# Attention and routed feed-forward on one core: three heads' maxima ahead in place of four, shifts one step later, queries normalised by ScalarE

**Trace summary.** The page is one execution under the profiler, slowest core; times in us unless marked ns, Lnnn a source line. Parts: engine busy times, 40 slices in busy tenths (PEclk is TensorE's granted clock), DMA queues, the critical chain, the costliest instruction groups (busy, mean ns, idle before and its releaser), DMA issues.

```text
span 1827.6 us, 39032 instructions
## 1 busy us (share of the span) xinstructions
PE 1708.8 (94%) x8920; PEld 995.3 (54%) x8921; DVE 1180.8 (65%) x2340; ACT 1008.7 (55%) x1938; POOL 437.4 (24%) x814
## 2 busy tenths in 40 slices
PE   3999999999999999999966999999998999999997
PEld 0333333333333333333325888888887888888885
DVE  7999998999999999998822434343443434344342
ACT  1687887878877877787762333333332333333332
POOL 2244444444444444444230000000000000000000
PEclk9899999999999999999997999999999999999999
DMA  7668677686786786776756211111115412122121
GB/s 122 114 139 163 147 148 146 142 155 151 143 166 138 148 166 137 150 161 141 195 173 249 103 46 46 35 46 37 44 46 213 177 60 69 52 63 69 52 69 35
DMA packets 179556, 212.81 MB, mean 116 GB/s; under 512 B 17408, under 2 KB 132096, under 8 KB 177984
## 3 DMA queue, kind: packets, MB, share of 16 engines
q1 hardware_dynamic: 174240, 195.23, 45.9%
q0 software_dynamic: 5280, 17.11, 2.8%
HBM read 102.11 MB, written 59.57 MB: 88 GB/s over the span
## 4 chain that ended last, share of the span: by engine, by line
PE 69%; DMA 12%; SPq 9%; issue 4%; DVE 2%; ACT 2%; POOL 1%; POOLq 0%; DVEq 0%; ACTq 0%
PE v_bank L864 21%; PE o_bank L913 20%; DMA qst<-qparts 8%; PE v_bank L743 7%; PE o_bank L771 7%; PE a_bank L757 7%; SPq L330 4%; PE a_bank L732 4%; SPq L343 3%; PE v_bank L732 3%; DMA sorted_rows<-row,slot 2%; DMA x_res<-in_x 1%; ACT probs L605 1%; DVE max_head L962 1%; SPq L336 0%
## 5 line engine op out<-in xcount | busy, mean ns | idle before, releaser
L605 ACT ACTIVATE probs<-a_bank 128x512 f32<-128x512 f32 x1024 | 533.4, 604 | 139.8 <-PE a_bank L757 138.9
L743 PE MATMUL v_bank<-kst,qst 96*128 (+1 forms) x1024 | 400.0, 394 | 63.9 <-DMA qst<-qparts 38.1
L913 PE MATMUL o_bank<-down_sb,act_t 128*128 x1584 | 412.0, 402 | 2.1 <-issue 2.1
L864 PE MATMUL v_bank<-up_sb,f_lnt 128*128 x1584 | 402.0, 403 | 4.1 <-issue 2.2
L757 PE MATMUL a_bank<-qst,kst 98*128 (+1 forms) x1024 | 391.8, 386 | 4.0 <-ACT probs L605 3.7
L864 PEld LDWEIGHTS v_bank<-up_sb,f_lnt 128*128 128x128 f32 x1584 | 294.0, 190 | 74.9 <-issue 9.3
L962 DVE TENSOR_REDUCE maxes<-v_bank 128x1 f32<-128x512 f32 x512 | 325.0, 676 | 2.5 <-PE v_bank L743 2.3
L962 DVE TENSOR_REDUCE max_head<-v_bank 128x1 f32<-128x512 f32 x512 | 318.7, 677 | 8.1 <-PE v_bank L743 7.7
L913 PEld LDWEIGHTS o_bank<-down_sb,act_t 128*128 128x128 f32 x1584 | 288.0, 188 | 63.0 <-issue 3.0
L771 PE MATMUL o_bank<-probs,vt 128*32 128x512 f32 x2048 | 275.5, 610 | 0.0
L1093 DVE TENSOR_TENSOR leaky<-v_bank,half_h 128x512 f32<-128x512 f32 x132 | 91.4, 692 | 253.7 <-ACT half_h L706 253.7
(11 more groups left out here) (99 smaller groups left out, 1368.4 us busy)
## 6 DMA issues: line engine op xcount, KB each, us to landing
kst<-kparts SPq DMA_DIRECT2D x192, 128.0 KB
qst<-qparts SPq DMA_DIRECT2D x192, 128.0 KB, 6.7
rows_in<-sorted_rows SPq DMA_DIRECT2D x66, 258.0 KB, 2.7
down_sb<-down_t SPq DMA_DIRECT2D x8, 2048.0 KB, 13.6
partial<-y_out SPq DMA_DIRECT2D x33, 256.0 KB, 2.9
part_in<-partial SPq DMA_DIRECT2D x33, 256.0 KB, 3.3
c_in<-in_ctx SPq DMA_DIRECT2D x32, 256.0 KB, 5.3
x_in<-in_x SPq DMA_DIRECT2D x32, 256.0 KB
```

What stands on the lines that cost most here:

```text
L605: nc.scalar.activation(probs[:, q % 4, hh, :], a_slot(it, s, hh)[0][:, :], ACT.Exp, scale=SCALE).then_inc(a_read, 1)
L743: nc.tensor.matmul(bank[:, :], qst[0:KR, b % RING, h, j * P:(j + 1) * P], kst[0:KR, b % RING, h, :], start=True, stop=True).then_inc(v_fil ...
L864: last = nc.tensor.matmul(h_bank[hs % 2][:, :], f_lnt[:, a, k, :], up_sb[:, expert, w, k, hs * 512:(hs + 1) * 512], start=(k == 0 and (a, ...
L913: last = nc.tensor.matmul(y_bank[:, :], act_t[:, a, k, :], down_sb[:, place, w, k, :], start=(k == 0 and (a, w) == PRODUCTS[0]), stop=(k = ...
```

**Timings so far.**

| what | before |
|---|---|
| median of the timed runs | 1827.93 us |
| span of the profiled execution | 1827.6 us |
| TensorE, VectorE, ScalarE, GpSimd busy in 300 to 700 us (400 us) | 382.81, 372.77, 320.68, 179.12 us |
| granted clock of TensorE in 300 to 700 us | 0.99 of 2.4 GHz |
| DMA share in 300 to 700 us | 0.73 |
| the 32 copies `maxes<-max_head`, one an iteration | first at 38.5 us, last at 902.5 us |
| the same copies, shortest / median / longest | 175 / 872 / 991 ns |
| eight of the query instructions (L976), shortest / median / longest | 953 / 1805 / 1832 ns |

**Computes.**

```python
def xattn(q, k, v):                      # q: layernorm(x), k = v: context; 32 batches
    b, d, m = q.shape                    # 32, 128, 512
    c, h = v.shape[1], 8
    qh = q.reshape(b * h, d // h, m)     # 16 rows per head
    kh = k.reshape(b * h, d // h, -1)
    vh = v.reshape(b * h, c // h, -1)
    qk = einsum('bdm,bdn->bmn', qh, kh) / sqrt(d // h)
    return einsum('bmn,bcn->bcm', softmax(qk, axis=-1), vh).reshape(b, c, m)

x = x + xattn(layernorm(x), ctx, ctx)
# feed-forward on layernorm(x): two experts (hidden 2048), argmax routing,
# h = x @ w_fc.T;  a = square(where(h >= 0, h, 0.5 * h));  out = (a @ w_proj.T) * top_weight
x = x + ffn(layernorm(x))
```

**Patch.** LEAD is 3 in place of 4, so that scores of the heads 0 to 2 only run ahead of their batch, and the first score of a new batch comes in step 5 in place of step 4. The transpose of the maxima and the shifts made from them move from step 4 to step 5, on every engine. The normalised queries `qf` are no longer made by VectorE as (x - mean) * rstd in step 5, but by ScalarE in its step 5 as x * rstd + bias, with the bias -mean * rstd made by one new GpSimd instruction. The copy of the carried maxima becomes a maximum over an added axis of length one.

```diff
--- before.py
+++ after.py
@@ -38,7 +38,7 @@
     HC = HH // P
     HI, LO = 0, 1
     ROW = M + 4
-    LEAD = 4
+    LEAD = 3
     SPLIT = 6
     KR = SPLIT * DH
     EPS = 1e-5
@@ -124,6 +124,7 @@
         mv1 = sb("mv1", [P, 2], F32)
         ve1 = sb("ve1", [P, 1], F32)
         rstd1 = sb("rstd1", [P, 1], F32)
+        bias1 = sb("bias1", [P, 1], F32)
         stats2 = sb("stats2", [P, 6], F32)
         ve2 = sb("ve2", [P, 1], F32)
         to_one = sb("to_one", [P, 1], BF16)
@@ -185,8 +186,8 @@
 
         k1_done, krest_done, k2_done, k3_done = (sem(n) for n in ("k1_done", "krest_done", "k2_done", "k3_done"))
         q1_done, qrest_done, q2_done, q3_done = (sem(n) for n in ("q1_done", "qrest_done", "q2_done", "q3_done"))
-        stats1_done, mv1_done, ve1_done, rstd1_done, q_done = (
-            sem(n) for n in ("stats1_done", "mv1_done", "ve1_done", "rstd1_done", "q_done"))
+        stats1_done, mv1_done, ve1_done, rstd1_done, bias1_done, q_done = (
+            sem(n) for n in ("stats1_done", "mv1_done", "ve1_done", "rstd1_done", "bias1_done", "q_done"))
         k_stacked, q_stacked = sem("k_stacked"), sem("q_stacked")
 
         v_filled, v_read = sem("v_filled"), sem("v_read")
@@ -247,7 +248,7 @@
 
 
         MORE = NCH
-        V_ORDER = [(s, j) for s in range(NQ) for j in range(NCH + (s in (0, 2, 4, 6)))]
+        V_ORDER = [(s, j) for s in range(NQ) for j in range(NCH + (s in (0, 2, 5, 6)))]
         A_ORDER = [(s, j) for s in range(NQ) for j in range(GH + (s in (1, 3, 5, 6)))]
 
         def quad(it, s):
@@ -255,7 +256,7 @@
             return (it, s + 1) if s < NQ - 1 else (it + 1, 0)
 
         def v_exists(it, s, j):
-            return has(score_head(it, s)[0]) if j < MORE else has(it + {0: -1, 2: -1, 4: 1, 6: 0}[s])
+            return has(score_head(it, s)[0]) if j < MORE else has(it + {0: -1, 2: -1, 5: 1, 6: 0}[s])
 
         def a_exists(it, s, j):
             return has(quad(it, s)[0]) if j < MORE else has(it + {1: 0, 3: 0, 5: 3, 6: -1}[s])
@@ -540,6 +541,11 @@
                     wait(pool, k2_done, b)
                     pool.tensor_tensor(krest[:, :], c_in[:, :], kparts[:, 0, :], ALU.subtract).then_inc(krest_done, 1)
                     power(rstd1[:, :], mv1[:, 1:2], ve1, mv1_done, ve1_done, rstd1_done, b)
+                    pool.wait_ge(rstd1_done, b + 1)
+                    wait(pool, q_done, b)
+                    settled(pool)
+                    pool.tensor_scalar(bias1[:, :], mv1[:, 0:1], rstd1[:, 0:1], -1.0, ALU.mult,
+                                       ALU.mult).then_inc(bias1_done, 1)
                 if has(it - 1):
                     power(row[:, M + 1:M + 2], row[:, M + 1:M + 2], ve2, mv2_done, ve2_done, rstd2_done, it - 1)
                 if has(it):
@@ -550,7 +556,7 @@
                     pool.tensor_tensor(kparts[:, 2, :], krest[:, :], kparts[:, 1, :], ALU.subtract).then_inc(k3_done, 1)
                 if has(it + 1):
 
-                    pool.wait_ge(v_read, v_through(it, 4, MORE))
+                    pool.wait_ge(v_read, v_through(it, 5, MORE))
                     wait(pool, c_stacked, 32 * (it + 1))
                     settled(pool)
                     pool.tensor_copy(cparts[:, 1, :], crest[:, :]).then_inc(c2_done, 1)
@@ -640,6 +646,13 @@
                     if s == 4 and has(b):
                         sc.wait_ge(krest_done, b + 1)
                         nc.scalar.activation(kparts[:, 1, :], krest[:, :], ACT.Copy).then_inc(k2_done, 1)
+                    if s == 5 and has(b):
+
+                        sc.wait_ge(bias1_done, b + 1)
+                        sc.wait_ge(x_loaded, 16 * (b + 1))
+                        wait(sc, qrest_done, b)
+                        nc.scalar.activation(qf[:, :], x_in[:, :], ACT.Identity, bias=bias1[:, 0:1],
+                                             scale=rstd1[:, 0:1]).then_inc(q_done, 1)
                     if s == 6 and has(b):
                         sc.wait_ge(q_done, b + 1)
                         wait(sc, q_stacked, 16 * SPLIT * b)
@@ -807,9 +820,9 @@
                     for k in range(NCH):
                         last = nc.tensor.transpose(bank[:, k * P:(k + 1) * P], o_norm[:, k, :], ident[:, :])
                     last.then_inc(v_filled, 1)
-                if s == 4:
-
-                    pe.wait_ge(v_read, v_through(it, 3, NCH - 1))
+                if s == 5:
+
+                    pe.wait_ge(v_read, v_through(it, 4, NCH - 1))
                     pe.wait_ge(head_copied, it + 2)
                     nc.tensor.transpose(bank[0:H * NCH, 0:P], maxes[:, :], ident[:, :]).then_inc(v_filled, 1)
                 if s == 6:
@@ -967,14 +980,6 @@
                     dve.wait_ge(x_loaded, 16 * (b + 1))
                     nc.vector.bn_stats(stats1[:, :], x_in[:, :]).then_inc(stats1_done, 1)
 
-            def queries(b):
-                if has(b):
-                    dve.wait_ge(rstd1_done, b + 1)
-
-                    wait(dve, q1_done, b)
-                    wait(dve, qrest_done, b)
-                    nc.vector.tensor_scalar(qf[:, :], x_in[:, :], mv1[:, 0:1], rstd1[:, 0:1], ALU.subtract,
-                                            ALU.mult).then_inc(q_done, 1)
 
             def step(it):
                 b, r = it + 3, it - 1
@@ -983,16 +988,16 @@
                         if (s, j) == (0, 0) and has(it + 1):
 
                             dve.wait_ge(v_read, v_through(it - 1, 7, NCH - 1))
-                            nc.vector.tensor_copy(maxes[:, 0:LEAD * NCH], max_head[:, :]).then_inc(head_copied, 1)
+                            nc.vector.reduce_max(maxes[:, 0:LEAD * NCH], max_head[:, :].unsqueeze(2),
+                                                 AX.X).then_inc(head_copied, 1)
                         if (s, j) == (1, 1):
                             input_stats(b)
                         if (s, j) == (5, 2):
-                            queries(b)
                             if isinstance(it, int) and it == -3:
                                 nc.vector.memset(kst[KR:KR + 2, :, :, :], 1.0).then_inc(v_const, 1)
                         if (s, j) == (1, 2) and has(b):
                             dve.wait_ge(stats1_done, b + 1)
-                            wait(dve, ve1_done, b)
+                            wait(dve, bias1_done, b)
                             settled(dve)
                             nc.vector.bn_aggr(mv1[:, :], stats1[:, :]).then_inc(mv1_done, 1)
                         if (s, j) == (3, 1) and has(r):
@@ -1015,7 +1020,7 @@
                             wait(dve, slot_done, r)
                             nc.vector.tensor_scalar(to_one[:, :], row[:, M + 2:M + 3], 0.0, None,
                                                     ALU.is_gt).then_inc(one_done, 1)
-                        if (s, j) == (4, 0) and has(it + 1):
+                        if (s, j) == (5, 0) and has(it + 1):
 
                             dve.wait_ge(head_copied, it + 2)
                         if v_exists(it, s, j):
@@ -1029,17 +1034,17 @@
                         wait(dve, scattered, 16 * r)
                         nc.vector.tensor_tensor(row[:, 0:M], v_slot(it, 2, MORE)[0][:, :], x_res[:, :],
                                                 ALU.add).then_inc(v_read, 1)
-                    if s == 4 and has(it + 1):
+                    if s == 5 and has(it + 1):
                         shifts(it, it + 1)
                     if s == 6 and has(it):
                         norm(it, s, it, 0)
 
             def shifts(it, b):
 
-                dve.wait_ge(v_filled, v_through(it, 4, MORE))
+                dve.wait_ge(v_filled, v_through(it, 5, MORE))
 
                 wait(dve, c_stacked, 32 * b)
-                top = v_slot(it, 4, MORE)[0][0:H * NCH, 0:P]
+                top = v_slot(it, 5, MORE)[0][0:H * NCH, 0:P]
                 nc.vector.tensor_scalar(cparts[:, 0, :], top, -1.0, None, ALU.mult).then_inc(c1_done, 1)
                 dve.wait_ge(c1_done, b + 1)
                 nc.vector.scalar_tensor_tensor(out=crest[:, :], in0=top, scalar=-1.0, in1=cparts[:, 0, :],
```

**Outcome.** The kernel now needs 2.5% more time.

The changed kernel takes 1869.03 us, the median of 4 runs (1863.75 to 1878.03), against 1827.7 us of the kernel before (median of 4 runs; the 1827.93 us above is of three of them). The ratio is 1.0248, with a 95% interval from 1.0215 to 1.0281: slower by 41 us, where the forecast was 29 us faster.

What follows compares the result with a forecast made beforehand. The prediction took VectorE and TensorE, both nearly full in the attention stage, as the bound. 1.4 us freed, less 0.3 us for shifts and 0.2 us for the scatter, made 0.9 us over 32 iterations, 29 us: 1799 us, range 1775 to 1820 us.

Steps and rivals of the forecast that it cites:

- the late shifts: Attention, step 7: shifts starting a step later still needed there; 0.3 us of new wait an iteration, not 1.4.
- 2.4 us less was forecast: VectorE, attention: queries 1.65 us and perhaps 0.75 us of the copy removed, together 2.4 us an iteration.
- VectorE's fullness: Attention: VectorE busy 372.8 of 400 us, about 26.0 us an iteration; would need 23.6 us and no longer pace.
- 0.8 us an iteration of TensorE's busy time: TensorE, attention: busy time should lose some 0.8 us of stretched waiting on VectorE's banks.
- the scatter's wait: VectorE, before overwriting the row: the scatter's latency does not shrink, so its wait grows by 0.2 us.
- The stacked queries: TensorE, new batch: first score a step, 3.3 us, later should end 0.6 us an iteration of waiting.
- The way to the other side: Attention: shifts' chain keeps 5.1 us, TensorE stands 1.5 us, scatter takes 0.4 us more; 0.5 us lost, 1844 us.
- TensorE's own length of an iteration: Attention: TensorE's own order of instructions, with the gaps left out, put at 25.8 us by timeline distances.
- The forecast gain of 1.4 us before its deductions: Attention, each iteration: 0.6 us of query waiting and 0.8 us of TensorE busy time freed, before 0.3 and 0.2 us given back.

**Why the prediction was wrong.**

**What made the kernel slower.** The shifts (the row maxima, transposed and negated, that are added to the scores before the exponential) stand in the fixed order of two other issuers. On GpSimd the second weight split comes behind the shifts' cast, and on the DMA queue its stores, the loads of context and x, and the stacking of the next keys come behind the shifts' two DMAs. The move by one step held all of them up, and the key parts, `x_in` and `x_res` came late to ScalarE and VectorE: in 400 us ScalarE waited 29.8 us for the key stacking (before 1.6 us), VectorE 23.5 and 18.0 us for the two loads (before it did not wait for them), and TensorE 20.0 us before its shifted products (before 0.3 us). The loop from one transpose of the maxima to the next, through split, stores, loads, stacking and ScalarE's key part, has one step more in its last leg; that leg grew by 2.0 us in the mean, the two others did not grow, and an iteration went from 27.87 to 29.06 us.

Shown from both sides: in the kernel before, with its heads and shifts untouched, one wait that holds the second weight split back until VectorE has read the last maximum of step 5 gave 1878.15 us against 1823.12 us; in the changed kernel, with its shifts as late as they are, the split ahead of the cast and the two stores ahead of the shifts' DMAs gave 1780.03 us against 1817.52 us of the kernel before, with 26.42 us an iteration and none of those waits. The move alone gave 1873.79 us against 1823.12 us, and the change without the move 1823.2 us. How much of the delay GpSimd's order makes and how much the DMA queue's was not separated.

**The step that failed.** The prediction priced the late shifts by their own chain, from the transpose to the landing of the second row against the start of step 7, at 0.3 us of new wait an iteration. That chain was judged well: step 7's first shifted product came 3.74 us after the transpose, as foreseen, the first shift DMA was issued 0.89 us after it in place of 1.87 us, and the product started 0.75 us after the transposes just ahead of it, 0.50 us before the change, with no wait for the shifts in the profile. The failure is what the prediction put at nothing without a reason: what is queued behind the shifts on GpSimd and on the DMA queue. It cost more than all that the change gained: an iteration came out 1.19 us longer. The rows to see it were there before: three of 14 key parts had already waited for the stacking, 1.6 us in all. The loop had about a microsecond to spare, not a step of 3.3 us.

**What VectorE was freed of.** The query instruction of 1.65 us left VectorE, and the carried maxima took 166 ns in place of 872 ns. VectorE's busy time fell from 26.0 us an iteration to 333.18 / 400 x 29.06 = 24.2 us, and with these two edits alone to 346.61 / 400 x 27.65 = 24.0 us; 2.4 us less was forecast, so the size was nearly right. But the prediction took VectorE's fullness for what paced the kernel, and counted 0.8 us an iteration of TensorE's busy time for it. With the two edits alone that busy time fell by 0.3 us (382.81 / 400 x 27.87 = 26.7 us to 381.20 / 400 x 27.65 = 26.4 us), and the kernel took 1823.2 us against 1823.12 us: in that kernel the whole term was worth nothing. Of the 26 us in 400 that VectorE was freed of, 4.4 us became a longer wait for the scatter and most of the rest short waits for TensorE's results. The forecast that the scatter's wait would grow by 0.2 us an iteration came out there (19.1 to 23.5 us in 400, 0.3 us an iteration); in the changed kernel VectorE waited for `x_res` before the same instruction. When GpSimd also issued the scatter earlier, TensorE and VectorE waited for queries and `x_res`, and the time was 1819.61 us against 1817.52 us. Which of the transfers closes the loop first in which iteration was not separated, so why the two edits alone gave nothing stays in part open.

The 1.65 us were in large part no work either. In the ten iterations of the kernel before that start between 300 and 560 us, each query instruction ended 0.27 to 0.29 us after a weight split of GpSimd that ran beside it. With the move alone, where the split comes later, VectorE's same instruction took 0.54 us in the mean. So the move by itself had freed VectorE of 1.1 us an iteration there (the copy of the carried maxima took 0.3 us longer, 1.17 us in the median), and the kernel was slower all the same.

**The stacked queries.** That a first score one step later would end TensorE's wait for them was right. It was 8.7 us in 400 us before, and it is gone from the stretch. It was worth less than what the other side of the same move cost.

**The way to the other side** that the prediction named was shifts whose chain keeps its 5.1 us and a longer wait for the scatter, 0.5 us an iteration lost, 1844 us. The measured loss was over twice that, 1.19 us, and came by another road; neither of the two conditions was met.

**TensorE's own length of an iteration** was put at 25.8 us. With almost nothing to wait for it took 26.42 us, 398.54 of 400 us busy (the stores ahead of the shifts). The forecast gain of 1.4 us before its deductions, 27.87 - 1.4 = 26.47 us, was within reach, then, but it was made up otherwise: of the 1.45 us gained in that kernel, some 1.1 us were waits that ended, not 0.6 us, and some 0.35 us were busy time, not 0.8 us. That the total came out so near is luck.

**What to carry to other kernels.**

When an instruction moves by a step, list what stands behind it in the order of each engine and each DMA queue that takes part, GpSimd and SyncE too; the wait it brings there is paid by transfers that have nothing to do with it. Look for loops from one iteration into the next. Any such loop adds up to the length of the iteration; it sets the pace where each of its instructions waits for the one ahead of it in the loop, and a small wait inside it, here 1.6 us in 400, says that little is left to spare. Mind the order in the other direction too: with the two stores ahead of the small shift transfers the kernel took 1780.03 us, with a 256 KB load ahead of them as well 1846.25 us, since they then landed after 3.3 us in place of 1.9 us. A full engine is a pacer only if the time follows when work is taken from it, and here, with that done alone, it did not. The fastest kernel has both that and the mended order; whether the order alone would be as fast was not run.

**What the runs showed of the hardware.**

**A copy and a maximum over one element.** A copy of 16 columns on VectorE took 872 ns in the median and 175 ns at the shortest. The timeline of the kernel before, VectorE and then GpSimd:

```profile
508.08 0.88 DVE L986 COPY maxes<-max_head 128x16 f32<-128x16 f32 x1
```

```profile
507.77 1.16 POOL L566 TENSOR_TENSOR qparts<-qrest,qparts 128x512 bf16<-128x512 f32 x1 [2.54 <-ACT qparts L649]
```

The copy ends at 508.96 us and GpSimd's instruction at 508.93 us: it stood until that was over. So did all ten copies between 300 and 570 us: each ended 0.03 us after GpSimd's instruction. The maximum over an axis of one did not. In the kernel after, VectorE and then GpSimd:

```profile
515.70 0.17 DVE L991 TENSOR_REDUCE maxes<-max_head 128x12 f32<-128x12 f32 x1
```

```profile
515.65 1.15 POOL L572 TENSOR_TENSOR qparts<-qrest,qparts 128x512 bf16<-128x512 f32 x1 [2.48 <-ACT qparts L662]
```

It took 0.17 us while the same instruction of GpSimd ran; with 16 columns, in the kernel with the move undone, it took 170 ns in the median of 32. The Trainium skill, "SBUF — State Buffer", section "SBUF: two separate sides", says that the port pair that VectorE and GpSimd share is an exclusive lock, held for a whole instruction, and that VectorE needs it for an operation in a 2-port mode, or with two SBUF inputs against a GpSimd operation that reads SBUF; the rows of the copy and of the maximum agree.

The query instruction stood in the same way. With the move alone it took 539 ns in the mean, where it took 1648 ns before:

```profile
L976 DVE TENSOR_SCALAR qf<-x_in,mv,rstd 128x512 f32<-128x512 f32 x13 | 7.0, 539 | 0.0
```

**The clock after short waits.** In the kernel with the move undone, TensorE waited 0.68 us and then 1.07 us, and the granted clock of the 7.5 us behind that was 0.58 (the figure after the five busy times), between its levels of 1.2 GHz (0.50) and 2.4 GHz (1.00). Its windows, then the two waits and a group of products on each side of them:

```profile
490.00:513.00 23.00, 22.39 (x135) 8.40 (x133) 18.85 (x36) 19.16 (x39) 9.40 (x19) 1.00 0.86 168
...
514.50:522.00 7.50, 6.83 (x25) 1.96 (x29) 6.44 (x13) 4.04 (x8) 2.29 (x4) 0.58 0.38 86
```

```profile
509.43 1.06 PE L784 MATMUL o_bank<-probs,vt 128*32 128x512 f32 x8
...
513.07 0.39 PE L770 MATMUL a_bank<-qst,kst 98*128 x1 [0.68 <-ACT probs L611]
514.53 0.39 PE L756 MATMUL v_bank<-kst,qst 96*128 x1 [1.07 <-DVE row L1035]
...
515.28 1.64 PE L784 MATMUL o_bank<-probs,vt 128*32 128x512 f32 x8
```

Eight products took 1.64 us in place of 1.06 us, so such a wait costs more than its own length. The mean clock from 300 to 700 us was 0.94 in the kernel with the late split alone and 1.00 in the fastest, where TensorE hardly waited, so a part of the slow kernel's time can be the clock's. The Trainium skill, "TensorE: Matmul & The Clock Gate", section "Part 1: The HAM clock gate (the "warmup" mystery)", describes a gate that sets the clock by how busy TensorE has been of late; the rows agree with that.
